# The second expert layer's first weights read in place by TensorE, at addresses from its registers

### What does this kernel compute?

```python
x = x + 0.5 * L0_ffn(layernorm(x))     # 24 experts, hidden 512, top 2
x = x + L0_attn(layernorm(x))          # linear attention, 16 heads
x = x + 0.5 * L0_ffn(layernorm(x))
x = x + 0.5 * L1_ffn(layernorm(x))
x = x + L1_attn(layernorm(x))          # causal attention with rotary positions
x = x + 0.5 * L1_ffn(layernorm(x))

def _L1_ffn_ref(hidden, ...):          # dense form of what the kernel computes sparsely
    router_probs = softmax(flat @ router_w + router_b)
    topk_probs, topk_idx = lax.top_k(router_probs, 2)
    weights = zeros_like(router_probs).at[arange(T)[:, None], topk_idx].add(topk_probs)
    shared_out = gelu(flat @ sw1 + sb1) @ sw2 + sb2
    h1 = gelu(einsum('td,edh->teh', flat, rw1) + rb1[None])
    expert_out = einsum('teh,ehd->ted', h1, rw2) + rb2[None]
    return shared_out + einsum('ted,te->td', expert_out, weights)
```

### What does the change do?

In the second expert layer VectorE no longer copies blocks. TensorE loads the places of the experts' blocks from the routing table to its own registers, up to eight tiles at once, and its first-layer matmuls and the bias selector's matmul take their stationary operand from `blocks` at the register's address. Units of the second layer take no block buffer any more, and TensorE doesn't wait for a copy there. The first expert layer stays as it was. The durations that the plan uses for these events change, and with them the order of the work on all engines.

```diff
@@ -11,7 +11,7 @@
 ALU = mybir.AluOpType
 ACT = mybir.ActivationFunctionType
 AX = mybir.AxisListType
-VECTOR, SYNC = mybir.EngineType.DVE, mybir.EngineType.SP
+VECTOR, SYNC, TENSOR = mybir.EngineType.DVE, mybir.EngineType.SP, mybir.EngineType.PE
 
 P = 128
 D = 128
@@ -170,10 +170,10 @@
         "r_rank": [[(VE, 0.6 + 3 * n, 0.1), (PE, 0.3 + n, 0.2)]], "r_slot": [[(VE, 2.4 + 5 * n, 0.1)]],
         "r_share": [[(VE, 0.8, 0.1)]], "r_end": [[(VE, 0.5, 0.1), (PE, 0.1, 0.2)]], "r_send": [[(VE, 0.3, 0.1)]],
         "scatter": [[(GP, 1.27 * TOP_K * layer.nt, 2.2)]], "gather": [[(GP, 1.27 * TOP_K * BT, 2.4)]], "add": [[(VE, 2.4, 0.1)]],
-        "regs": [[(VE, 1.2, 0.1)], [(SY, 1.2, 0.1)]],
-        "bring": [[(VE, 0.47 if unit == 1 else 0.6, 0.1)], [(SY, 0.45 * unit + 0.08, 0.0), (DMA, 1.1, 2.0)]],
+        "regs": [[(VE if layer is L0 else PE, 1.2, 0.1)], [(SY, 1.2, 0.1)]],
+        "bring": ([[(VE, 0.47, 0.1)]] if layer is L0 else []) + [[(SY, 0.45 * unit + 0.08, 0.0), (DMA, 1.1, 2.0)]],
         "fetch": [[(SY, 1.3, 0.0), (DMA, 1.1, 2.0)]],
-        "l1": [[(PE, 0.75, 0.22), (SC, 0.62, 0.16)]], "l2": [[(PE, 1.04 if unit == 1 else 1.09, 0.22)]], "ystore": [[(SC, 0.55, 0.15)] + copied(256)],
+        "l1": [[(PE, 0.75 if layer is L0 else 0.95, 0.22), (SC, 0.62, 0.16)]], "l2": [[(PE, 1.04 if unit == 1 else 1.09, 0.22)]], "ystore": [[(SC, 0.55, 0.15)] + copied(256)],
         "la_qk": [[(PE, 1.85, 0.2), (SC, 1.3, 0.15)]], "la_vg": [[(PE, 1.85, 0.2), (SC, 1.3, 0.15)]],
         "la_second": [[(PE, 2.4, 0.2), (VE, 1.4, 0.1)]], "la_soft": [[(SC, 5.0, 0.15), (VE, 1.4, 0.1)]],
         "la_heads": [[(PE, 1.0, 0.2), (VE, 0.2, 0.1)]],
@@ -597,15 +597,18 @@
                 if unit % (LOAD_GROUPS * per_group) == units[0] % (LOAD_GROUPS * per_group):
                     yield from self.stage("regs", s, p, unit // per_group)
                 ev = Ev("bring", s, p, unit)
-                yield Take(self.blocks, [ev], 1)
+                if layer is L0:
+                    yield Take(self.blocks, [ev], 1)
                 yield Take(self.second, [ev], layer.unit)
                 self.spawn(bring(unit), rank)
 
         def second(unit):
             g, bring = unit // per_group, Ev("bring", s, p, unit)
             yield from self.stage("l2", s, p, unit)
-            for pool, user in ((self.hid, Ev("l1", s, p, unit)), (self.blocks, bring), (self.second, bring)):
-                self.give(pool, user)
+            self.give(self.hid, Ev("l1", s, p, unit))
+            self.give(self.second, bring)
+            if layer is L0:
+                self.give(self.blocks, bring)
             left[g] -= 1
             if not left[g]:
                 y = Ev("ystore", s, p, g)
@@ -761,7 +764,7 @@
         half = sb("half", [P, HALF_KEPT], F16)
         bias = sb("bias", [P, BIAS_KEPT], F16)
         blocks = {layer: sb(f"blocks_{layer.name}", [P, layer.E * layer.block], F32) for layer in (L0, L1)}
-        expert_block = slots("expert_block", plan.blocks.n, (max(l.block * l.unit for l in (L0, L1)),))
+        expert_block = slots("expert_block", plan.blocks.n, (L0.block,))
         slot_index = [sb(f"slot_index{s}", [P, TOP_K, NT], I32) for s in range(STREAMS)]
         share = [sb(f"share{s}", [P, TOP_K, NT], F32) for s in range(STREAMS)]
         tile_expert = [sb(f"tile_expert{s}", [1, 2, MAX_TILES], I32) for s in range(STREAMS)]
@@ -940,7 +943,8 @@
         experts_counted = signals("experts_counted", VE, r_end=1)
         experts_named = signals("experts_named", VE, r_send=1)
         routed = signals("routed", VE, r_share=1)
-        block_copied = signals("block_copied", VE, bring=1)
+        block_copied = [Signal(ctx.enter_context(nc.semaphore(f"block_copied{s}")), [ev for ev in plan.order[VE] if ev.kind == "bring"], {"bring": 1}, s)
+                        for s in range(STREAMS)]
         attn_sized = signals("attn_sized", VE, la_second=2)
         soft_done = signals("soft_done", VE, la_soft=2)
         masked = signals("masked", VE, la_heads=1)
@@ -1221,19 +1225,40 @@
                         m = t.do.matmul(bk[:, P * i:P * i + P], flipped[:, at], v[:, at], start=(j == 0), stop=(j == i))
                 m.then_inc(attn_made[ev.s].sem, 1)
 
+            def load_places(ev):
+                layer = LAYER[ev.p]
+                team = ev.i // layer.groups
+                n = min(LOAD_GROUPS * BT, layer.tiles * (team + 1) - BT * ev.i)
+                t.wait_ge(*experts_named[ev.s].after(Ev("r_send", ev.s, ev.p, team)))
+                _, regs = nc.values_load_multi_w_load_instructions(
+                    tile_expert[ev.s][0:1, 0, BT * ev.i:BT * ev.i + n], engines=[TENSOR], min_val=0, max_val=(layer.E - 1) * layer.block,
+                    skip_runtime_bounds_check_because="the counts keep them in range")
+                return {BT * ev.i + i: r for i, r in enumerate(regs)}
+
+            def block_for(ev, j):
+
+                layer, bring = LAYER[ev.p], Ev("bring", *ev[1:])
+                if layer is L0:
+                    return expert_block[plan.blocks.at[bring]]
+                return blocks[layer][:, bass.ds(place[ev.s, ev.p][ev.i * layer.unit + j], layer.block)]
+
             def layer1(ev):
                 layer = LAYER[ev.p]
                 H, C = layer.H, layer.chunks
                 first = ev.i * layer.unit
                 rows, bring = Ev("fetch", ev.s, ev.p, first // BT), Ev("bring", *ev[1:])
                 X = turned_mem[plan.turned.at[rows]].bitcast(F16).rearrange("p (h t n) -> p t h n", t=BT, h=2)
-                blk, hb = expert_block[plan.blocks.at[bring]], bank_of(ev)
+                hb = bank_of(ev)
                 t.wait_ge(*fetch_landed[plan.turned.at[rows]].after(rows))
-                t.wait_ge(*block_copied[ev.s].after(bring))
+                if layer is L0:
+                    t.wait_ge(*block_copied[ev.s].after(bring))
+                else:
+                    t.wait_ge(*w1_low.after_all(w1_splits))
+                    t.wait_ge(select_loaded[layer], 16)
                 bank_free(ev)
                 for j in range(layer.unit):
                     xh, xl = X[:, (first + j) % BT, 0, :], X[:, (first + j) % BT, 1, :]
-                    high, low, _ = block_parts(blk[:, j * layer.block:(j + 1) * layer.block], H)
+                    high, low, _ = block_parts(block_for(ev, j), H)
                     for c, at in enumerate(spans(C)):
                         out = hb[:, j * H + c * P:j * H + c * P + P]
                         t.do.matmul(out, high[:, at], xh, start=True, stop=False)
@@ -1246,7 +1271,7 @@
                 H, C = layer.H, layer.chunks
                 first = ev.i * layer.unit
                 l1, bring, group = Ev("l1", *ev[1:]), Ev("bring", *ev[1:]), Ev("out", ev.s, ev.p, first // BT)
-                blk, second = expert_block[plan.blocks.at[bring]], second_mem[plan.second.at[bring]]
+                second = second_mem[plan.second.at[bring]]
                 hid, ob = hid_mem[plan.hid.at[l1]], bank_of(group)
                 t.wait_ge(*hidden_gelu[ev.s].after(l1))
                 t.wait_ge(*second_landed[plan.second.at[bring]].after(bring))
@@ -1254,13 +1279,14 @@
                 bank_free(group)
                 for j in range(layer.unit):
                     out = ob[:, D * ((first + j) % BT):D * ((first + j) % BT) + D]
-                    select = block_parts(blk[:, j * layer.block:(j + 1) * layer.block], H)[2]
+                    select = block_parts(block_for(ev, j), H)[2]
                     t.do.matmul(out, select, bcol("b2_0" if layer is L0 else "b2_1"), start=True, stop=False)
                     for c in range(C):
                         at = slice(j * H + c * P, j * H + c * P + P)
                         m = t.do.matmul(out, hid[:, at], second[:, at], start=False, stop=(c == C - 1))
                 m.then_inc(expert_out[ev.s].sem, 1)
 
+            place = {}
             for ev in plan.order[PE]:
                 kind = ev.kind if ev else None
                 if kind in ("split_0", "split_1"):
@@ -1301,6 +1327,8 @@
                     causal_flip(ev)
                 elif kind == "ca_out":
                     causal_out(ev)
+                elif kind == "regs":
+                    place[ev.s, ev.p] = {**place.get((ev.s, ev.p), {}), **load_places(ev)}
                 elif kind == "l1":
                     layer1(ev)
                 elif kind == "l2":
@@ -1686,9 +1714,7 @@
                 old = plan.blocks.before[ev]
                 if old:
                     v.wait_ge(*expert_out[old.s].after(Ev("l2", *old[1:])))
-                for j in range(layer.unit):
-                    m = v.do.tensor_copy(blk[:, j * layer.block:(j + 1) * layer.block],
-                                         blocks[layer][:, bass.ds(place[ev.i * layer.unit + j], layer.block)])
+                m = v.do.tensor_copy(blk, blocks[layer][:, bass.ds(place[ev.i], layer.block)])
                 m.then_inc(block_copied[ev.s].sem, 1)
 
```

### What does the profiler show before the change?

One profiled execution on the slowest core, in us unless ns is written; L12 is line 12 of the kernel. 1 busy time (PEld: TensorE's weight loads), 2 busy tenths in 40 slices (PEclk: granted clock), 3 DMA queues, 4 the chain that ended last, 5 costly groups with the idle time before them and its releaser, 6 DMA issues.

```text
span 1176.1 us, 24359 instructions
## 1 busy us (share of the span) xinstructions
PE 918.4 (78%) x8684; PEld 799.0 (68%) x8684; DVE 697.2 (59%) x2518; ACT 482.4 (41%) x808; POOL 502.5 (43%) x519
## 2 busy tenths in 40 slices
PE   4388898699998289899349999794999979995670
PEld 3138887577897267798248899683777767784660
DVE  6858722276684076648128832589689977884131
ACT  1144433167544056543215444352535535552230
POOL 0370007760005770000775461776724176427745
PEclk9998999799999598999769999997999989997985
DMA  9478999685587294496458799964844159535982
GB/s 331 132 227 203 240 248 313 169 184 130 121 213 212 70 188 98 118 200 181 131 113 204 174 276 219 242 169 119 192 114 119 51 141 212 132 112 143 248 198 71
DMA packets 393096, 204.59 MB, mean 174 GB/s; under 512 B 148240, under 2 KB 374928, under 8 KB 392848
## 3 DMA queue, kind: packets, MB, share of 16 engines
q1 hardware_dynamic: 376592, 169.45, 59.6%
q0 software_dynamic: 16384, 33.59, 10.0%
HBM read 116.97 MB, written 58.72 MB: 149 GB/s over the span
## 4 chain that ended last, share of the span: by engine, by line
PE 38%; issue 25%; POOL 12%; DVE 10%; DMA 9%; ACT 4%; SPq 2%; DVEq 0%; POOLq 0%
PE bank L1261 12%; POOL rows L1877 8%; POOL got L1896 4%; DMA turned<-rows 4%; PE bank L1239 3%; PE bank L1241 3%; PE bank L1240 3%; PE bank L1115 2%; PE bank L1105 2%; PE bank L1096 2%; PE bank L1143 2%; PE bank L1085 2%; PE bank L1258 1%; PE bank L1199 1%; PE bank L1072 1%
## 5 line engine op out<-in xcount | busy, mean ns | idle before, releaser
L1877 POOL DMA_INDIRECT rows<-rows_sent,slot_index x256 | 250.5, 979 | 507.5 <-issue 397.7
L1261 PE MATMUL bank<-second,hid 128*128 128x128 f32 x2560 | 361.2, 289 | 0.0
L1690 DVE COPY expert_block<-blocks_l 128x576 f32 (+1 forms) x416 | 156.2, 405 | 325.8 <-PE bank L1261 319.6
L1261 PEld LDWEIGHTS bank<-second,hid 128*128 128x128 f32 x2560 | 328.2, 197 | 9.8 <-issue 6.3
L1239 PE MATMUL bank<-turned,expert_block 128*128 128x128 f16 x1280 | 235.8, 226 | 109.4 <-DMA turned<-rows 97.1
L1896 POOL DMA_INDIRECT got<-y_l,slot_index x256 | 251.0, 980 | 160.4 <-DMA y_l<-y 83.9
L1400 ACT ACTIVATE hid<-bank 128x512 f32<-128x512 f32 x320 | 188.1, 598 | 301.4 <-PE bank L1241 277.5
L1241 PE MATMUL bank<-turned,expert_block 128*128 128x128 f16 x1280 | 236.1, 226 | 0.0
L1240 PE MATMUL bank<-turned,expert_block 128*128 128x128 f16 x1280 | 236.0, 226 | 0.0
L1239 PEld LDWEIGHTS bank<-turned,expert_block 128*128 128x128 f16 x1280 | 130.8, 102 | 117.7 <-DMA turned<-rows 99.8
L1240 PEld LDWEIGHTS bank<-turned,expert_block 128*128 128x128 f16 x1280 | 129.8, 101 | 3.8 <-issue 2.3
(11 more groups left out here) (180 smaller groups left out, 1191.1 us busy)
## 6 DMA issues: line engine op xcount, KB each, us to landing
second<-in_w_dram SPq DMA_DIRECT2D x234, 256.0 KB, 5.7
y_l<-y SPq DMA_DIRECT2D x104, 256.0 KB
second<-in_w_dram SPq DMA_DIRECT2D x192, 128.0 KB
hid<-in_w_dram SPq DMA_DIRECT2D x18, 256.0 KB, 3.5
rows<-rows_sent,slot_index POOLq DMA_INDIRECT x256
got<-y_l,slot_index POOLq DMA_INDIRECT x256
rows<-set SPq DMA_DIRECT2D x1, 3584.0 KB, 18.2
rows<-set SPq DMA_DIRECT2D x7, 512.0 KB, 4.9
```

The lines of the kernel that those rows point to most:

```text
L1261: m = t.do.matmul(out, hid[:, at], second[:, at], start=False, stop=(c == C - 1))
L1690: m = v.do.tensor_copy(blk[:, j * layer.block:(j + 1) * layer.block], blocks[layer][:, bass.ds(place[ev.i * layer.unit + j], layer.block)])
L1877: d = g.do.indirect_dma_start(rows_dram[s][ev.i], at, rows[:, 2 * D * i:2 * D * i + 2 * D], None)
```

### How long did it take before?

| | before |
|---|---|
| median of 3 runs | 1173.75 us (1170.4 to 1178.39) |
| profiled execution: time / span | 1177.41 / 1176.1 us |
| TensorE matmuls busy | 918.4 us (78%) |
| TensorE weight loads busy | 799.0 us (68%) |
| VectorE busy | 697.2 us (59%) |
| ScalarE busy | 482.4 us (41%) |
| GpSimd busy | 502.5 us (43%) |
| chain that ended last | PE 38%, issue 25%, GpSimd 12%, VectorE 10%, DMA 9%, ScalarE 4% |
| mean granted TensorE clock | 0.919 of full speed |

### Did it help?

Faster: a run takes 2.5% less time than it did.

| | before | after |
|---|---|---|
| median (10 runs each) | 1175.65 us (1170.4 to 1180.17) | 1146.72 us (1138.92 to 1149.9) |
| ratio | | 0.9747, 95% interval 0.9716 to 0.9778 |
| span of the profiled execution | 1176.1 us | 1142.5 us |
| TensorE matmuls busy | 918.4 us (78%) | 914.2 us (80%) |
| VectorE busy | 697.2 us (59%) | 647.4 us (57%) |

The kernel became 29 us faster, 2.5%. That is far more than the 6 us of the forecast, and within its range of 1140 to 1198 us.

What follows compares the result with a forecast made beforehand. The prediction took the second expert layer's two streams, with little slack on TensorE or VectorE, as the bound; -28 + 12 + 10 made about -6 us, likeliest 1167 us, range 1140 to 1198.

Steps and rivals of the forecast that it cites:

- The order, priced at 6 us either way: All engines' lists: the new order of work that follows the change moves the time by as much as the sum, about 6 us.
- 28 us for VectorE's relief: Second expert layer: of some 55 us of copies and 70 us of waits, a fifth to a quarter on the path.
- 12 for the loads of places: TensorE loads 192 places in 24 batches, estimated 1 us each, half hidden under row transfers: 12 us lost.
- 10 for register addresses: TensorE: 1344 register operations of 46 ns, 62 us; a third shows, 20 us, about half of that on the path.
- The other side of the forecast: First-layer matmuls at the sequencer's pace: TensorE gains 62 plus 24 us, 50 outlast the 28 gained, 1196 us; slower by over 1%: 0.32.
- TensorE hardly waits for the copies: Before TensorE's first-layer weight loads: 0.2 us of waiting for the copies, against 26.8 us for the transposed rows.
- the gain must be indirect: VectorE, working in order: copies and their waits hold back rotary, normalising and routing work behind them; about 28 us.
- the forecast's own mechanism: Second expert layer: VectorE's copies and waits removed, TensorE's loads and register addresses added; -28 + 12 + 10, about -6 us.

### Why the prediction missed the size

The likeliest case was a gain of 6 us: 28 us won by taking the copies from VectorE, 12 and 10 us lost on TensorE, and a new order of work worth as much as the sum either way. The kernel gained 29 us (1175.65 to 1146.72). The main cause is the order of the lists: the new order alone, with all copies kept, won 17 us, where the forecast allowed 6 us either way. The other 12 us came with the copies gone, and only in this order; in the old one the change was worth nothing.

| | blocks copied by VectorE | weights read in place |
|---|---|---|
| order of the kernel before | 1175 us | 1174.6 us |
| order of the kernel after | 1158.4 us | 1146.7 us |
| another order, one number of the plan changed | 1165.4 us | 1165.9 us |

(The orders of the last line differ from each other.)

- The order, priced at 6 us either way. This is the step that failed by most. With the new order, and all copies kept and waited for, the kernel took 1158.4 us: 17 us, more than half of the gain. It wasn't earned by having no copies: with the estimate for TensorE's first-layer event at 0.85 instead of 0.95 us, and the same work, the changed kernel took 1165.9 us, and with the estimate for the copies at 0 instead of 0.6 us the kernel before took 1165.4 us. Three orders spread the in-place kernel over 28 us and the copying one over 17 us. No row of the trace before could tell this, but the plan could, without the chip: its own simulation, run from the kernels' source, ends at 1164.9 us before, at 1146.7 us after, and at 1162.3 us with 0.85 for 0.95. It ranks the three as they were measured. (With the copies at 0 us it ends at 1149.0, but leaves their time out.)
- 28 us for VectorE's relief, as a fifth to a quarter of 55 us of copies and 70 us of waits. This failed as a mechanism: the two don't add up to one pot. No price of the waits showed. In the new order, copies that nothing waits for and that wait for nothing but each other cost 17 us, and copies with 38.7 us of waits for TensorE 12 us, each known to about 5 us. A wait taken from one instruction came up in front of a later one: VectorE stood 69.3 us in front of copies before, and afterwards 51 us longer for gathered rows than before. The copies had a price that depends on the order: 5.5 us in the old one (1180.1 us with the copies and their waits, 1174.6 us without them, TensorE reading in place in both), 12 to 17 us in the new one. In the old order TensorE's list seems to fix the moment: between 900 and 940 us VectorE was freed to 15 of 20 us while TensorE stayed at 18 to 19, and the first scatter of the last round still started at 930 us instead of 934. With the new order, and the copies kept, it started at 907 us.
- 22 us for TensorE, 12 for the loads of places and 10 for register addresses. Adding both to the kernel before, with nothing taken away, made it 5 us slower (ratio 1.0048, 1.0022 to 1.0074). The mechanism was right and its size too high. A load of eight places takes 0.6 us and not 1; VectorE's own loads in the trace before take 599 ns (median), so that this term could have been read from a row. There are five register operations a tile, not seven, 960 of 46 ns, since two matmuls share an address where they read the same slice. And most of them hide: with register addresses in the old order 62 of 302 groups of three first-layer matmuls took some 0.25 us and the others mostly 0.17, as before. That is about 5 us, an estimate that leaves little for the loads of places; no run divides the two. The other side of the forecast, 62 us at the sequencer's pace, showed in these groups alone.
- That TensorE hardly waits for the copies, and that the gain must be indirect, was right. So was the direction, but it came with the order: without the new order the forecast's own mechanism gave 0.999 (0.9964 to 1.0017), neither way. The range held the result because it was wide (58 us), not because it was built on the order.

In sum: in the old order -5.5 for the copies and +5 for TensorE make zero. The reordering, which came with the change, won 17 us, and let the missing copies win 12 more. A part of such a gain is to be had without the change: 1165.4 us. Why this order is better than its neighbours is not settled beyond where it is better. In TensorE's list the first routing product of the last round stands behind 36 of the 48 first-layer units of the round before, against 46 in the old order, and the scatter that it opens started at 892 instead of 934 us; but the in-place kernel in its other order has 37 units ahead of it and starts that scatter at 892 us as well, and is 19 us slower. What differs there is the second team: its routing product stands behind 44 of those 48 units in the kernel after and behind all 48 in the slower order, and its scatter starts at 927 and 944 us. That this makes the 19 us is not shown.

### What carries over to other kernels?

Where a change alters a generated schedule, run the generator first and look at what it says of the order; then measure the change in the old order and the old work in the new order before giving the gain to the mechanism, and try a neighbour of each plan; a single comparison of two orders carries a spread of its own, here 17 to 28 us. An in-order engine's wait is not a saving in reserve: here, in the old order, 69.3 us of waits went with the copies, 66 us came up in front of gathered rows alone, and the waits and 48 us of busy time together were worth 5.5 us. Busy time that is taken from the second engine can pay in one order (12 to 17 us) and much less in another (5.5 us), so its price belongs to the order.

### What was not expected?

- A register operation on TensorE takes 46 ns, as on VectorE, and 960 of them with 24 loads of eight places cost the kernel 5 us in all, though TensorE is 78% busy. In most units the weight loads keep their step of 0.05 to 0.06 us; in others three loads take 0.25 instead of 0.17 us. A median hides this (the step's is 56 ns before and after), and so does a single unit. In-place reading left the weight load's own duration as it was (98 ns before and after, median).
- What the idle time is named after can change without the idle time: with register operations in front of the weight loads, 33.4 us mostly under transposed rows became 31.9 us mostly under "issue", in the same order of work.
- The profile of the kernel before shows TensorE's granted clock at 0.64 of full speed from 800 to 820 us, where it was busy 4.79 of 20 us, and at 0.91 in the kernel after, where it was busy 16.56 us.
